# The expert limits of a mixture-of-experts layer, searched with sums of signs on ScalarE instead of counts on VectorE

### What is the reference?

```python
B, S, D = x.shape                       # 8, 512, 256
T = B * S                               # 4096
cap = max(1, T // E)                    # 512 tokens for each of 8 experts
logits = xt @ Wg
probs = jax.nn.softmax(logits, axis=-1)
pT = probs.T
_, top_idx = jax.lax.top_k(pT, cap)
sel = jnp.zeros((E, T), dtype=bool).at[jnp.arange(E)[:, None], top_idx].set(True)
masked = jnp.where(sel, pT, -jnp.inf)
assigned = sel.any(axis=0)
tok2exp = jnp.where(assigned, jnp.argmax(masked, axis=0), jnp.argmax(pT, axis=0))
...
x = x + attention(xn) + experts(xn)
```

### What does the change do?

The float bits of the chances are split once into a whole number of the high 16 bits and one of the low 14 bits, both held as floats. For 8 steps the search goes over the high numbers, for 7 over the low ones, where values whose high part lies above the limit found are set to 2^15 and those below it to 0. VectorE makes the three candidates, negated and moved by a half; ScalarE takes `Sign(value + candidate)` with its accumulator giving the sum of signs, three times per step, one slot later than VectorE counted before. The total over partitions is now a sum of signs, compared with 2 * 512 - 4096. The slots of `total` and `bisect_take` stay. At the last step the limit's bits are put together again.

```diff
--- before.py
+++ after.py
@@ -59,6 +59,10 @@
 VW = D + 1
 ROW = 2 * E
 BITS = 30
+HIGH_BITS = 16
+LOW_BITS = BITS - HIGH_BITS
+HIGH_STEPS = HIGH_BITS // 2
+WEIGHTS = [2.0 ** b for n in (HIGH_BITS, LOW_BITS) for b in range(n - 2, -1, -2)]
 ROUTED = 3
 SPLIT = 6
 SCATTER_AFTER = (1, 4, 6, 8, 10)
@@ -93,6 +97,7 @@
 STEPS = [(0, u) for u in (1, 6, 12, 18, 24, 29, 34)] + [(n, u) for n in (1, 2) for u in (2, 8, 14, 20)]
 at_slot = lambda n, u: (n + u // SLOTS_ROW, u % SLOTS_ROW // NSJ, u % NSJ)
 COUNT_AT = {at_slot(n, u): it for it, (n, u) in enumerate(STEPS)}
+MARK_AT = {at_slot(n, u + 1): it for it, (n, u) in enumerate(STEPS)}
 TOTAL_AT = {at_slot(n, u + (5 if n else 4)): it for it, (n, u) in enumerate(STEPS)}
 TAKE_AT = {at_slot(n, u + (6 if n else 5)): it for it, (n, u) in enumerate(STEPS)}
 assert 2 * len(STEPS) == BITS
@@ -183,7 +188,7 @@
         pick64 = sb("pick64", [P, 2, P], BF16)
         late64 = sb("late64", [P, 2, P], BF16)
         id64 = sb("id64", [P, HALF], BF16)
-        bits = sb("bits", [P, BITS // 2, 3], U32)
+        steps = sb("steps", [P, BITS // 2, 3], F32)
         epst = sb("epst", [P, 1], F32)
         tables = sb("tables", [P, 3 * X * NT + TILES * X], F32)
         seg, rank8, lim = (tables[:, i * X * NT:(i + 1) * X * NT].rearrange("p (e t) -> p e t", e=X) for i in range(3))
@@ -220,8 +225,11 @@
         thr8 = sb("thr8", [P, X], F32)
         thr = sb("thr", [P, 1], F32)
         cand = sb("cand", [P, 3], F32)
+        nthr = sb("nthr", [P, 2], F32)
+        high = sb("high", [P, 1], F32)
         cnt1 = sb("cnt1", [P, 3], BF16)
         hit = sb("hit", [P, X, NT], BF16)
+        third = sb("third", [P, X, NT], BF16)
         cnt = sb("cnt", [P, X], BF16)
         acc = sb("acc", [P, 3], F32)
         met = sb("met", [P, 1], F32)
@@ -232,8 +240,7 @@
         gtb = sb("gtb", [P, X, NT], BF16)
 
         prt = rr[0][:, :, :].rearrange("p e t -> p (e t)")
-        third = rr[1][:, :, :].bitcast(BF16)[:, :, 0:NT]
-        prt_e = prt.rearrange("p (e t) -> p e t", e=X)
+        low_of, high_of = (r[:, :, :].rearrange("p e t -> p (e t)") for r in rr[1:])
         pos = sb("pos", [P, NT], I32)
         ecmp = sb("ecmp", [P, TILES, X], F32)
         eidf = sb("eidf", [P, TILES], F32)
@@ -320,6 +327,7 @@
         y_zero, y_made, y_copied = sem("y_zero"), sem("y_made"), sem("y_copied")
         y_turned, y_scaled, pair_made, yp_made = sem("y_turned"), sem("y_scaled"), sem("pair_made"), sem("yp_made")
         pj_made, xadd_made = sem("pj_made"), sem("xadd_made")
+        cand_made = sem("cand_made")
         cnt_made, tot_made = sem("cnt_made"), sem("tot_made")
         rt_dve, rt_pe = sem("rt_dve"), sem("rt_pe")
         masks_made = sem("masks_made")
@@ -645,7 +653,7 @@
                 pool.memset(vt[:, 4 * p:4 * p + 4].rearrange("p b t h w -> p (b t h) w")[:, :, D:VW], 1.0).then_inc(const_made, 1)
             mark(pool.memset(empty[:, :], 0.0))
             pool.sem_inc(const_made, 1)
-            pool.memset(thr[:, :], 0.0).then_inc(const_made, 1)
+            pool.memset(nthr[:, :], 0.0).then_inc(const_made, 1)
 
             def empty_list(part):
                 n_ = TILES // FILLS
@@ -727,7 +735,7 @@
             mark(pool.memset(seg[:, :, 0:1], 0.0))
             for k in range(BITS // 2):
                 for j in range(3):
-                    pool.memset(bits[:, k, j:j + 1], (j + 1) << (BITS - 2 - 2 * k)).then_inc(pool_step, 1)
+                    pool.memset(steps[:, k, j:j + 1], (0.5 if k < HIGH_STEPS else -0.5) - (j + 1) * WEIGHTS[k]).then_inc(pool_step, 1)
             step[0] += 3 * BITS // 2
             for k in range(SLOTS):
                 pool.memset(place[:, k:k + 1], float(X ** k)).then_inc(pool_step, 1)
@@ -897,6 +905,15 @@
                 act.wait_ge(y_made, G + 1)
                 after(act, y_turned, G - 1)
                 act.activation(ysb[:, G % 2, :], bank[6], ACT.Copy).then_inc(y_copied, 1)
+
+            def count_marks(it):
+                act.wait_ge(cand_made, it + 1)
+                values = high_of if it < HIGH_STEPS else prt
+                with nc.allow_low_precision("sums of 256 signs are exact"):
+                    for j, marks in enumerate((hit, gtb, third)):
+                        last = act.activation(marks[:, :, :].rearrange("p e t -> p (e t)"), values, ACT.Sign,
+                                              bias=cand[:, j:j + 1], accum_out=cnt1[:, j:j + 1])
+                last.then_inc(cnt_made, 1)
 
             def copy_pair(m, cols):
                 act.wait_ge(pair_made, m + 1)
@@ -966,6 +983,8 @@
                                 expert_scale(QUARTERS_AT[n, g, late])
                         if v in COPY_AT:
                             copy_y(COPY_AT[v])
+                        if (n, g, k) in MARK_AT:
+                            count_marks(MARK_AT[n, g, k])
                         if v in PACK_AT:
                             copy_pair(PACK_AT[v], slice(0, S))
                     if G == G_SPLIT - 1:
@@ -1137,24 +1156,42 @@
 
                 dve.wait_ge(prt_made, 1)
                 mark(dve.tensor_copy(prt, bank[7][:, 0:256]))
-
-            def bisect_count(it):
-                mark(dve.tensor_tensor(cand[:, :].bitcast(U32), thr[:, :].bitcast(U32).broadcast_to([P, 3]), bits[:, it, :],
-                                       ALU.bitwise_or))
-                with nc.allow_low_precision("counts up to 256 are exact"):
-                    for j, marks in enumerate((hit, gtb, third)):
-                        last = dve.tensor_scalar(marks[:, :, :], prt_e, cand[:, j:j + 1], None,
-                                                 ALU.is_ge, ALU.add, accum_out=cnt1[:, j:j + 1])
-                last.then_inc(cnt_made, 1)
+                mark(dve.tensor_scalar(high_of.bitcast(U32), prt.bitcast(U32), LOW_BITS, None, ALU.logical_shift_right))
+                mark(dve.tensor_copy(high_of, high_of.bitcast(U32)))
+
+            def to_low_bits():
+
+                mark(dve.tensor_scalar(high[:, :], nthr[:, 0:1], -1.0, None, ALU.mult))
+                mark(dve.tensor_scalar(low_of.bitcast(U32), prt.bitcast(U32), (1 << LOW_BITS) - 1, None, ALU.bitwise_and))
+                mark(dve.tensor_copy(low_of, low_of.bitcast(U32)))
+                mark(dve.tensor_scalar(low_of, low_of, 1.0, None, ALU.add))
+                mark(dve.scalar_tensor_tensor(out=low_of, in0=high_of, scalar=high[:, 0:1], in1=low_of,
+                                              op0=ALU.is_equal, op1=ALU.mult))
+                mark(dve.tensor_scalar(prt, high_of, high[:, 0:1], 2.0 ** (LOW_BITS + 1), ALU.is_gt, ALU.mult))
+                mark(dve.tensor_tensor(prt, prt, low_of, ALU.add))
+
+            def next_candidates(it):
+                if it == HIGH_STEPS:
+                    to_low_bits()
+                part = it // HIGH_STEPS
+                dve.tensor_scalar(cand[:, :], steps[:, it, :], nthr[:, part:part + 1], None, ALU.add).then_inc(cand_made, 1)
 
             def bisect_take(it):
 
                 dve.wait_ge(tot_made, it + 1)
-                mark(dve.tensor_scalar(acc[:, :], bank[7][:, 384:387], float(CAP), None, ALU.is_ge, ALU.add, accum_out=met[:, :]))
+                mark(dve.tensor_scalar(acc[:, :], bank[7][:, 384:387], float(2 * CAP - T), None, ALU.is_ge, ALU.add,
+                                       accum_out=met[:, :]))
                 dve.sem_inc(tot_read, 1)
-                mark(dve.tensor_scalar(found[:, :], met[:, :], float(1 << (BITS - 2 - 2 * it)), None, ALU.mult))
-                mark(dve.tensor_tensor(thr[:, :].bitcast(U32), thr[:, :].bitcast(U32), found[:, :].bitcast(U32), ALU.bitwise_or))
+                part = it // HIGH_STEPS
+                mark(dve.scalar_tensor_tensor(out=nthr[:, part:part + 1], in0=met[:, :], scalar=-WEIGHTS[it],
+                                              in1=nthr[:, part:part + 1], op0=ALU.mult, op1=ALU.add))
                 if it == BITS // 2 - 1:
+                    mark(dve.tensor_scalar(thr[:, :].bitcast(U32), high[:, :], 1.0, None, ALU.mult))
+                    mark(dve.tensor_scalar(found[:, :].bitcast(U32), nthr[:, 1:2], -1.0, None, ALU.mult))
+                    mark(dve.tensor_scalar(thr[:, :].bitcast(U32), thr[:, :].bitcast(U32), LOW_BITS, None,
+                                           ALU.logical_shift_left))
+                    mark(dve.tensor_tensor(thr[:, :].bitcast(U32), thr[:, :].bitcast(U32), found[:, :].bitcast(U32),
+                                           ALU.bitwise_or))
                     dve.sem_inc(thr_made, 1)
 
             e8 = lambda ap: ap[:, :, None].broadcast_to([P, X, NT])
@@ -1320,7 +1357,7 @@
                         if (n, g, k) in TAKE_AT:
                             bisect_take(TAKE_AT[n, g, k])
                         if (n, g, k) in COUNT_AT:
-                            bisect_count(COUNT_AT[n, g, k])
+                            next_candidates(COUNT_AT[n, g, k])
                         if (n, g, k) in routing:
```

### Where does the old version spend its time?

How to read it: one execution, slowest core, us unless ns; L and a number is a source line. 1 busy time by engine, 2 the same in 40 slices (tenths; PEclk the granted TensorE clock), 3 DMA queues, 4 the chain that set the end, 5 groups by cost and what they waited for, 6 DMA issues and landing times.

```text
span 566.7 us, 13117 instructions
## 1 busy us (share of the span) xinstructions
PE 484.7 (86%) x4823; PEld 283.5 (50%) x4823; DVE 418.9 (74%) x861; ACT 344.2 (61%) x648; POOL 268.7 (47%) x471
## 2 busy tenths in 40 slices
PE   1989997678687797797788997989999999889896
PEld 1446653233333343343343443347999999645444
DVE  4888749998979889789989775674656656796442
ACT  3556664036657577576458675566666666775872
POOL 3796653435736448446447988650200000066750
PEclk9999999555979999999799997899999999999999
DMA  8899987634424245344225568755544442456632
GB/s 259 280 232 243 313 299 266 235 97 139 132 68 134 76 145 148 85 141 119 64 66 183 177 195 251 275 159 109 148 131 112 105 99 62 131 188 199 207 119 74
DMA packets 97958, 91.62 MB, mean 162 GB/s; under 512 B 30855, under 2 KB 88967, under 8 KB 97887
## 3 DMA queue, kind: packets, MB, share of 16 engines
q1 hardware_dynamic: 88856, 72.56, 43.1%
q0 software_dynamic: 5152, 14.53, 8.4%
q10 hardware_dynamic: 3888, 3.70, 2.1%
HBM read 43.92 MB, written 40.50 MB: 149 GB/s over the span
## 4 chain that ended last, share of the span: by engine, by line
PE 61%; DVE 20%; ACT 8%; issue 4%; DMA 3%; POOL 3%; SPq 0%; DVEq 0%; ACTq 0%; POOLq 0%
PE ps L1486 11%; PE ps L1597 9%; DVE mx L1066 9%; PE ps L1352 8%; PE ps L1466 7%; PE ps L1587 6%; ACT pr_all L963 5%; PE ps L1514 4%; PE ps L1588 3%; PE ps L1389 3%; DVE mx L1061 2%; PE ps L1496 2%; PE ps L1383 2%; PE ps L1461 2%; ACT ysb L899 1%
## 5 line engine op out<-in xcount | busy, mean ns | idle before, releaser
L963 ACT ACTIVATE pr_all<-ps 128x512 f32<-128x512 f32 x320 | 179.1, 598 | 91.3 <-PE ps L1466 89.1
L1066 DVE TENSOR_REDUCE mx<-ps 128x2 f32<-128x768 f32 (+1 forms) x192 | 157.6, 863 | 19.7 <-PE ps L1389 18.2
L1466 PE MATMUL ps<-qs,ks 64*128 64x512 f16 (+3 forms) x512 | 108.4, 317 | 18.5 <-ACT pr_all L963 15.1
L775 POOL TENSOR_SCALAR_AFFINE_SELECT pr_all<-pr_all 128x256 f32<-128x256 f32 (+1 forms) x168 | 70.4, 447 | 94.5 <-ACT pr_all L963 94.1
L1486 PE MATMUL ps<-pr_all,vt 128*17 128x512 f32 (+1 forms) x992 | 82.0, 450 | 0.2 <-DVE yqp L1115 0.2
L1389 PE MATMUL ps<-ks,qs 64*128 64x384 f16 (+3 forms) x512 | 77.5, 333 | 0.0
L1383 PE MATMUL ps<-step,pick 64*128 64x128 bf16 (+1 forms) x640 | 55.0, 223 | 24.8 <-DVE mx L1066 20.1
L1466 PEld LDWEIGHTS ps<-qs,ks 64*128 64x128 f16 x512 | 36.0, 98 | 58.5 <-ACT pr_all L963 41.2
L1383 PEld LDWEIGHTS ps<-step,pick 64*128 64x128 bf16 x640 | 28.3, 98 | 68.5 <-DVE mx L1066 34.9
L814 POOL DMA_INDIRECT w_low<-sorted_results,pos x16 | 15.3, 958 | 98.5 <-ACT pr_all L963 96.2
L1597 PE MATMUL ps<-vt,pr_all 128*128 x312 | 57.4, 273 | 0.8 <-DVE pr_all L1268 0.7
(11 more groups left out here) (222 smaller groups left out, 911.9 us busy)
## 6 DMA issues: line engine op xcount, KB each, us to landing
qs<-q_parts SPq DMA_DIRECT2D x64, 100.0 KB
ks<-k_parts SPq DMA_DIRECT2D x64, 96.0 KB
sorted_rows<-ecmp POOLq DMA_DIRECT2D x10, 512.0 KB, 5.9
sorted_results<-pr_all SPq DMA_DIRECT2D x39, 128.0 KB, 1.9
k_parts<-pr_all SPq DMA_DIRECT2D x16, 256.0 KB, 2.8
q_parts<-pr_all SPq DMA_DIRECT2D x16, 256.0 KB, 2.8
w_h<-in_L_ffn_W_dram SPq DMA_DIRECT2D x16, 256.0 KB, 3.6
w_l<-in_L_ffn_W_dram SPq DMA_DIRECT2D x16, 256.0 KB
```

The costliest lines, as they stand in the source:

```text
L775: pool.affine_select(out=v, in_=v, compare_op=ALU.is_ge, fill=0.0, base=0, pattern=[[0, blocks], [1, P]], channel_multiplier=-1).then_inc( ...
L963: act.activation(dst, src, ACT.Exp, scale=SCORE).then_inc(exp_made, 1)
L1066: last = dve.tensor_reduce(mx[:, n1 % 2, :, 2 * g + c, t], ps[:, 2 * (u % 2):2 * (u % 2) + 2, c0:c0 + w], AX, ALU.max)
L1466: last = pe.matmul(dst[:, c0:c0 + w], ks[rows, p, 2 * g + i, t * P:(t + 1) * P], qs[rows, p, 2 * g + i, t * P:S], start=not masked, stop=T ...
```

### How fast was the old version?

| | |
|---|---|
| median of three runs | 568.92 us |
| the profiled execution | 568.49 us, span 566.7 us |
| mean granted TensorE clock | 0.942 |
| busy share of the span: TensorE, VectorE, ScalarE, GpSimd | 86%, 74%, 61%, 47% |
| 120 to 145 us: busy TensorE, VectorE, ScalarE | 22.10, 22.89, 16.34 of 25 us |
| 240 to 265 us: the same | 22.31, 20.95, 17.85 of 25 us |

### Faster or slower?

Run time stayed within half a per cent, up by 0.39%.

The changed kernel takes 569.36 us (median of 39 runs, 566.59 to 573.88) against 566.91 us for the kernel before (39 runs, 564.70 to 570.96): a ratio of 1.0039, 95% interval 1.0025 to 1.0054. It is 0.4% slower, some 2.2 us by the ratio (the medians differ by 2.45 us), where 1% faster was forecast. The profiled execution of the changed kernel took 569.44 us, with a span of 567.6 us.

The account below looks back on a forecast made before the run. In the search no engine was taken as free, VectorE as fullest; about 4 us gained in batch 0 and 2 in batches 1 and 2 gave 568.9 - 6 = 563 us, predicted as 563.5, range 557 to 570.

Parts of the forecast that it names:

- 1% faster: Whole kernel: 563.5 us predicted, range 557 to 570; chance of faster 0.62, within half a per cent 0.22.
- VectorE as the fullest engine, with its counts on the chain that ended last: Search, about 120 to 240 us: VectorE busy 22.89 of 120 to 145 us; counts on the last-ending chain, 1.29 us each.
- 6 us in all from VectorE's lower load, 4 of them in batch 0: Search batches: about 4 us gained in batch 0 (7 steps), about 2 in batches 1 and 2 (8 steps).
- the 18 us of the sum: VectorE's net work removed: 22 us saved over 15 steps, about 4 us given back.
- there wasn't much to win: Batches with the search take about 40 us, batches 3 to 5, with routing in its place, about 39.
- The signs' place in ScalarE's idle time: ScalarE, 120 to 265 us: 42 us idle before its exponentials, against 21 us of added signs.
- the strongest one to the slower side: Signs hold exponentials, score banks and TensorE most of 1.4 us per block: 5 us net, 574 us; slower overall 0.16.
- 1.4 us of signs per step: ScalarE, each search step: three activations of 256 elements at 0.47 us each, 21 us in all.
- About 4 us of VectorE's time for the new number form: VectorE: two passes when chances are turned, six over 256 values before step 8, four small operations at the end.

### Why the forecast of 1% faster was wrong

**Main cause.** What VectorE's relief brought, the signs on ScalarE took back in full, and a conversion that the change needs stalled TensorE besides. With neither counts nor signs the kernel took 0.9831 of the time before (9.6 us less), with the signs 1.0039, so the 15 blocks of three signs cost 2.08%, 11.8 us (some 9 to 14 by the intervals), or 0.79 us of the 1.58 us of each block. The second part is the refresh for the low bits, the six VectorE passes over 256 values with which the search turns from the high numbers to the low ones: with these passes taken out, the kernel took 0.9968 of the time before, so they cost 0.71%, 4.0 us (some 2 to 6 by the intervals). The move to ScalarE without them is worth 1.8 us, with them it loses 2.2. The two figures, 11.8 and 4.0, overlap and are not to be added: the passes are also in the kernel without counts and signs, and part of their price is that the signs wait for them. Another pair of runs gives the same sum: the new number form, with the counts left on VectorE, cost 4.6 us, and moving the counts from there to ScalarE gained 2.4.

The traces show where it happened. VectorE makes the shift rows (`cc`) once for each batch; from those of one batch to those of the next, one execution of each kernel took (us):

| kernel | batch 0 | batch 1 | batch 2 | all three |
|---|---|---|---|---|
| before | 42.23 | 44.49 | 42.01 | 128.73 |
| changed | 43.66 | 45.23 | 42.31 | 131.20 |
| changed, no counts and no signs | 37.70 | 41.96 | 40.54 | 120.20 |
| before, with the signs added on ScalarE | 44.05 | 44.69 | 44.64 | 133.38 |
| new numbers, counted on VectorE | 42.14 | 48.94 | 41.98 | 133.06 |
| changed, without the six passes | 43.00 | 43.58 | 42.14 | 128.72 |

In the three batches with the search the signs cost 11.0 us (131.20 against 120.20) and the relief brought 8.5. The six passes stand in batch 1: of the 2.5 us by which the changed kernel is longer than that without them, 1.65 lie there. The rest of the 4.0 us can't be placed. Without the passes these batches take what they took before (128.72 and 128.73 us), so the gain of 1.8 us isn't in the search; in these two traces the difference lies in batch 5 (39.98 against 43.70 us), where the kernel before ran from 350 to 355 us at a granted clock of 0.50 and the other at 1.00.

**VectorE as the fullest engine, with its counts on the chain that ended last: right, and underrated.** I expected 6 us in all from VectorE's lower load, 4 of them in batch 0. The kernel without any counting ran 9.6 us faster, with the new number form still in it, and it was 8.8 us ahead by the start of batch 3; batch 0 gained 4.5 us. The work taken off was less than the 18 us of the sum: VectorE's busy time fell by 11.2 us. The counts took 1.29 us a step, as read, but the candidates became dearer instead of cheaper (341 ns in the mean, after 231). The batches were also read wrongly beforehand: those with the search were put at about 40 us and the next three at about 39, from which I took that there wasn't much to win; they took 42.9 and 43.6 us in the mean.

**The signs' place in ScalarE's idle time: this step failed.** I had counted 42 us of idle time in front of the exponentials, and the 6 us of gain left next to nothing for 21 us of signs; they cost 11.8 us. That time was not free. In this kernel the scores go to two banks in turn, so TensorE can be at most two slots ahead of the exponentials, and ScalarE's idle time is its wait for TensorE in the same loop (42.3 us of waits for scores between 120 and 265 us). Three signs ahead of a due exponential hold up the next scores and, as TensorE has one queue, the maxima's matmuls behind them too. In the stretch of the search TensorE waited 22.2 us for exponentials instead of 7.9, and for VectorE's maxima and shift rows 3.0 instead of 10.7. Even with VectorE as full as before, the same signs added on ScalarE, with nobody waiting for their results, cost 4.5 us (ratio 1.0080). I had named this road as the strongest one to the slower side, at 5 us net (2.2 were measured), and given slower only 0.16.

**1.4 us of signs per step: nearly right.** A sign over 256 values took 0.50 us and the read of its accumulator 0.19 us, partly under it, 0.49 us from start to start; I had put 0.47. A block took 1.58 us to the end of its last read, and the exponential behind it started 1.49 us after the first sign. ScalarE's busy time grew by 20.6 us, where 21 had been forecast. So the amount of ScalarE's work was right, and its price was not.

**About 4 us of VectorE's time for the new number form: the work was about right, the price not.** Counted on VectorE, the new numbers added 4.0 us to its busy time (418.9 to 422.9), and the kernel took 4.6 us more. I had taken the 4 us off the VectorE sum, and a third of that sum was to show in the time. But the six passes stand in one chain in batch 1, each waiting for the one before, then the candidates, then ScalarE's signs, then the exponential: 6.6 us from the last two high bits (173.46 us) to TensorE's next scores (180.03 us), of which TensorE stood still for 3.67. Before the change those slots had one step's counts between them. The stall has a tail: TensorE was busy 0.36 us of 176 to 180 us, and then worked at half clock through 180 to 184 us and partly to 188; without the passes the clock stayed at 1.00 there. One of the passes took 1.22 us where it took 0.29 in another kernel, while GpSimd had an instruction of 1.16 us under way; that is an estimated 0.9 us of the chain (1.22 less 0.29). Taking the mean clocks of the timed runs (0.9388 with the passes, 0.9433 without) and some 250 to 320 us per 1.0, the slopes of the two kernels' own runs, an estimated 1.1 to 1.4 us of the 4.0 goes with the clock.

The page "TensorE: Matmul & The Clock Gate" of the Trainium skill, section "What's actually happening", says that a gate passes either all or half of the clock pulses, by how busy the engine has been recently. The trace agrees: the granted clock fell to 0.50 behind the stretch with 0.36 us of work in 4. It doesn't fall behind every thin stretch: with 1.55 us of work between 188 and 192 us the kernel before kept 1.00.

**What the lower clock did to a control.** The new numbers counted on VectorE took 1.0081, and without the six passes 1.0096, where 0.998 to 1.002 had been expected. Its mean clock was 0.928 against 0.9425 beside it, in every one of its runs at or below 0.937. So on VectorE's side the passes' price didn't show, and the 4.0 us hold for the kernel with the signs on ScalarE alone, whose own interval (0.9937 to 0.9999) barely leaves out no change. A cost of the number form in every step isn't what replaced it: batch 0, with 7 of the 15 steps, took 42.11 us there and 42.14 with the passes, after 42.23 before. Why the clock falls in batches 1 and 2 of that kernel is open.

**Open.** Whether it is the length of a block of three signs or their sum that costs the 11.8 us isn't shown: with the signs in three slots the waits for exponentials fell from 22.2 to 15.0 us, but the sum over partitions waited 9.9 us for the last sign and the kernel took 1.0086. Later slots for the sums weren't tried. How much of the gain of the kernel without signs comes from its other limits, by which other tokens are chosen, wasn't separated either, but 8.8 of the 9.6 us were there before any token was placed.

### What carries over to other kernels?

Idle time of an engine inside a loop with two buffers isn't room by itself. Here 15 blocks of 1.6 us, on an engine with 42 us of idle time, cost 4.5 us where nobody waited for their results and 11.8 us where the search did. Before you count on the room, add such blocks alone to the old kernel, with results that nobody reads. Whether shorter blocks would have cost less isn't shown here. A move between engines often brings a conversion with it; put the chain of the conversion on the clock, from its first input to the first instruction that waits behind it, and not its sum, and look for a slower clock behind a stall of TensorE. Then compare the time of the changed stretch itself, from one mark to the next: a gain of half a per cent in the whole can stand somewhere else.

### What did the runs show of the hardware?

- A small operation of VectorE can take as long as one of GpSimd. `TENSOR_SCALAR` over 256 float values took 1.22 us from 174.79 us while GpSimd's `TENSOR_TENSOR` ran from 174.69 to 175.85; the same operation took 0.29 us in the kernel that counts on VectorE. There the integer `TENSOR_SCALAR` before it met GpSimd's `TENSOR_TENSOR` (from 172.89 us) and took 1.16 us from 173.04 us, where it took 0.29 in the changed kernel. The candidates, 3 values wide, took 218 to 1218 ns as `TENSOR_SCALAR`, where the `TENSOR_TENSOR` before took 151 to 528. The page "SBUF — State Buffer" of the Trainium skill, section "SBUF: two separate sides", calls the port pair that these two engines share an exclusive lock, which the one that starts first holds for its whole instruction. The rows agree: both times GpSimd's instruction started first, and VectorE's ended some 0.15 us behind it (176.01 after 175.85 us, 174.20 after 174.05).
- Sign and Exp alternated 15 times with no table load (`ACT_TABLE_LOAD`) between them: the changed kernel shows four loads of 1283 ns in all, as the kernel before.
- 0.01 of mean granted clock goes with some 3 us in this kernel (slopes of 247 us over 41 runs of the changed kernel and 341 over 21 runs of the one before, per 1.0). This is a slope and not a cause: which of the two moves the other isn't shown. In the traces the places of the dips differ from kernel to kernel (0.57 between 156 and 164 us before the change, 1.00 there in the changed kernel), and differences of half a per cent can come with them.
